# Maxima in two transfers begun half a step sooner, zero fills over the loop, small products behind the query pair

### What does this kernel compute?

```python
q, k, v = (split_heads(h @ W) for W in (Wq, Wk, Wv))          # h: layernorm(x), modulated
cov = einsum('bhsd,bhtd->bhst', q - mean(q), k - mean(k)) / D
scores = cov + var(q)[..., None] * var(k)[..., None, :] / D    # ddof=1
x = x + ga * ((softmax(scores) @ v) @ Wo)
h = layernorm(x) * (1 + cb) + sb
logits = h @ router_w.T + router_b                             # the top 2 of 8 experts
# per expert: its tokens gathered (capacity 256), y = a * (b * sigmoid(b)) @ W_out,
# weighted by the softmax of the two logits and added back to x with gate gb
```

### Which lines change?

The four transfers of a unit's maxima (two halves by two parts, one row each) become two, one for each part, each writing two rows 64 apart; the high part's is issued as soon as ScalarE has written it. TensorE's transpose of the maxima stands half a step earlier (in the middle of step 1 and no longer at its end), as do `split_high` and `split_low`. The zero fill of `choice_rows` is cut from 2 transfers of 1 MB into 4 of half of that, issued in the four units of the second batch; the 2 fills of `slot_rows` go out in units 1 and 2 behind the loads; GpSimd waits for each kind only where it first scatters into it. On TensorE the small jobs `outputs`, `wo` (its first half), `h2T`, `logit` and `place` move from the end of a step to just behind its second `queries`, ahead of the last `keys` and `values`; VectorE's `residual` comes one place earlier.

```diff
@@ -190,7 +190,7 @@
         gate = xn_room[:, 0:2 * FC * CAP].rearrange("p (i s) -> p i s", i=2)
         hid = xn_room[:, 2 * FC * CAP:4 * FC * CAP].rearrange("p (i f s) -> p i f s", i=2, f=FC)
         sq_room = room(sq[:, :, :, :], "iws")
-        FILL = 4 * S
+        FILL = 2 * S
         NCLEAR = 2 * N * E // (P * FILL)
         zeros = sq_room[:, 0:FILL]
         NEMPTY = 2
@@ -231,7 +231,7 @@
         s_c, s_wmod, s_wv, s_wo, s_rw, s_ew = (
             sem(n) for n in ("s_c", "s_wmod", "s_wv", "s_wo", "s_rw", "s_ew"))
         s_wqk = [sem(f"s_w{n}") for n in "qk"]
-        s_clear = sem("s_clear")
+        s_clear, s_zero = sem("s_clear"), sem("s_zero")
         s_store = [sem(f"s_store{b}") for b in range(B)]
         s_load = [sem(f"s_load{g}") for g in range(G)]
         s_mload = [sem(f"s_mload{i}") for i in range(2)]
@@ -296,7 +296,7 @@
-        POST = {(0, 3): "attnT", (1, 0): "wo", (2, 0): "h2T", (2, 2): "logit", (3, 0): "place"}
+        BESIDE_QUERY = {(1, 0): "wo", (2, 0): "h2T", (2, 2): "logit", (3, 0): "place"}
@@ -372,13 +372,15 @@
             def load_max(b, g, i):
-                sp.wait_ge(mpart_ok, b * G + (g + 1))
-                for r in range(2):
-                    for part in range(2):
-                        row = r * HALF_ROWS + MAX_ROW + part
-                        sp.dma_start(q_op[row:row + 1, g, :, :].rearrange("o h s -> o (h s)"),
-                                     max_part[r * PT:(r + 1) * PT, i, part, :]).then_inc(s_mload[i], 16)
-
+                for part, done in enumerate((mpart_hi, mpart_ok)):
+                    sp.wait_ge(done, b * G + (g + 1))
+                    row = MAX_ROW + part
+                    sp.dma_start(q_op[row:row + HALF_ROWS + 1:HALF_ROWS, g, :, :].rearrange("o h s -> o (h s)"),
+                                 max_part[:, i, part, :]).then_inc(s_mload[i], 16)
+
+            assert NEMPTY == 2 and NCLEAR == G
+            empty_v = slot_rows.rearrange("(a p k) r -> a p k r", a=NEMPTY, p=P)
+            zero_v = choice_rows.rearrange("(a p r) e -> a p (r e)", p=P, r=FILL // E)
             for n in range(len(RUNS)):
                 sp.wait_ge(part0_ok[0], n + 1)
                 store_run(0, 0, n, False)
@@ -400,15 +402,6 @@
                         load_max(b, g + 1, (g + 1) % 2)
                     elif b < B - 1:
                         load_max(b + 1, 0, 0)
-                    if (b, g) == (0, 1):
-
-                        sp.wait_ge(empty_ok, 2)
-                        er = slot_rows.rearrange("(a p k) r -> a p k r", a=NEMPTY, p=P)
-                        for a in range(NEMPTY):
-                            sp.dma_start(er[a], empty_rows[:, :, :]).then_inc(s_clear, 16)
-                        zr = choice_rows.rearrange("(a p r) e -> a p (r e)", p=P, r=FILL // E)
-                        for a in range(NCLEAR):
-                            sp.dma_start(zr[a], zeros).then_inc(s_clear, 16)
                     if b < B - 1:
                         if g == 0:
                             sp.wait_ge(s_store[b + 1], 16 * 4 * len(RUNS))
@@ -416,6 +409,11 @@
                             store(b + 2, (g - 2,))
                         sp.wait_ge(key_mm, (b * G + (g + 1)) * (HU * TB))
                         load(b + 1, g)
+                        if b == 0 and g in (1, 2):
+                            sp.wait_ge(empty_ok, 2)
+                            sp.dma_start(empty_v[g - 1], empty_rows[:, :, :]).then_inc(s_clear, 16)
+                        elif b == 1:
+                            sp.dma_start(zero_v[g], zeros).then_inc(s_zero, 16)
                         if b == B - 2 and g > 0:
                             to, of = ((up_sb, w_up.rearrange("n e f -> e n f")), (gt_sb, v_gate.rearrange("n e f -> e n f")),
@@ -568,6 +566,8 @@
                 pool.wait_ge(token_ok, max(1, b))
                 pool.wait_ge(w2_ok, n + 1)
                 pool.wait_ge(dest_ok, n + 1)
+                if b == 0:
+                    pool.wait_ge(s_clear, 16 * NEMPTY)
                 for k in range(2):
                     for t in range(t0, t1):
                         j = k * TB + t
@@ -576,7 +576,6 @@
                             in_=routed[:, b % 2, t, :], in_offset=None,
                             bounds_check=SLOTS - 1, oob_is_err=False).then_inc(s_scat[b % 2], 16)
-            pool.wait_ge(s_clear, 16 * (NEMPTY + NCLEAR))
             def next_values(b, groups):
                 for g in groups:
                     pool.wait_ge(pv_mm, ((b - 1) * G + (g + 1)) * TB)
@@ -596,6 +595,7 @@
                     for job in jobs:
                         step(job)
+            pool.wait_ge(s_zero, 16 * NCLEAR)
             for e in range(NE):
                 pool.wait_ge(slotw_ok, e // EP + 1)
                 pool.wait_ge(dn_ok, e + 1)
@@ -714,7 +714,7 @@
                 act.wait_ge(max_t, u + 1)
                 if u >= 2:
-                    act.wait_ge(s_mload[u % 2], 32 * (u - u % 2))
+                    act.wait_ge(s_mload[u % 2], 16 * (u - u % 2))
                 nc.scalar.activation(max_part[:, u % 2, 0, :], misc[0:HU * TB, 0:P], ACT.Copy).then_inc(mpart_hi, 1)
             split_high(0)
@@ -722,9 +722,9 @@
                 for g in range(G):
                     u = b * G + g
                     for t in range(TB):
-                        if t == 2 and u + 1 < UNITS:
-                            split_high(u + 1)
                         for i, h in enumerate(KEY_ORDER):
+                            if (t, i) == (1, HU - 1) and u + 1 < UNITS:
+                                split_high(u + 1)
                             n = (u * TB + t) * HU + i
                             act.wait_ge(key_mm, n + 1)
                             if u * TB + t >= 2:
@@ -1063,9 +1063,8 @@
             def beside(u, b, g, t, r):
-                if t == 2 and u + 1 < UNITS:
-                    if r == 1:
-                        split_low(u + 1)
+                if (t, r) == (1, 2) and u + 1 < UNITS:
+                    split_low(u + 1)
                 if t == 3 and (g == 0 and b > 0 or g == 3):
                     if r == 0:
                         denominators(u // 2 - 1)
@@ -1074,7 +1073,7 @@
                 if b == 0:
                     return
                 done, now = JOBS[b - 1], (g, t, r)
-                if now == (1, 1, 1):
+                if now == (1, 1, 0):
                     residual(done)
                 elif now == (1, 2, 2):
                     stats_2(done, 0)
@@ -1345,7 +1344,7 @@
                 n, (r, h) = (u * TB + t) * HU + i, divmod(KEY_ORDER[i], HP)
                 if t == 0 and i == 0:
-                    pe.wait_ge(s_mload[u % 2], 64 * (u // 2 + 1))
+                    pe.wait_ge(s_mload[u % 2], 32 * (u // 2 + 1))
                 bank, back = key_bank(n)
                 if back == 0:
                     pe.wait_ge(max_ok, UNITS * PT)
@@ -1382,8 +1381,9 @@
                     last = nc.tensor.transpose(misc[:, t * P:(t + 1) * P], oT[:, t * P:(t + 1) * P], ident[:, :])
                 last.then_inc(out_t, 1)
-            def post_step(job, what):
+            def post_step(job, what, tiles=None):
                 b, n, t0, t1, bank = job
+                t0, t1 = tiles or (t0, t1)
                 if what == "attnT":
                     pe.wait_ge(attn_ok, (b + 1) * G // 2 + n - b)
                     for t in range(t0, t1):
@@ -1394,7 +1394,8 @@
                     pe.wait_ge(attnT_ok, n + 1)
                     for t in range(t0, t1):
                         last = mm(ps[:, bank, t * P:(t + 1) * P], attnT[:, t * P:(t + 1) * P], wo_ga[:, b, :], start=True, stop=True)
-                    last.then_inc(wo_mm, 1)
+                    if t1 == job[3]:
+                        last.then_inc(wo_mm, 1)
                 elif what == "h2T":
                     pe.wait_ge(x1_ok, n + 1)
                     pe.wait_ge(xn2_ok, n + 1)
@@ -1443,6 +1444,35 @@
                     pe.wait_ge(var_ok, B - 1)
                     maxima(0)
+            def next_maxima(u, b, g):
+
+                if u + 1 == UNITS:
+                    return
+                if g == 0 and b > 0:
+                    pe.wait_ge(attn_ok, u // 2 - 1)
+                elif g == 1 and b > 0:
+                    pe.wait_ge(x1_ok, b)
+                elif g == 2 and b > 0:
+                    pe.wait_ge(h2T_ok, b)
+                elif g == 3 and b > 0:
+                    pe.wait_ge(pos_used, b)
+                else:
+                    pe.wait_ge(mpart_ok, u + 1)
+                maxima(u + 1)
+
+            def beside_query(u, b, g, t):
+
+                if (g, t) == (1, 0):
+                    post_step(JOBS[b - 1], "wo", (0, TB // 2))
+                    return
+                if (g, t) == (2, 0):
+                    pe.wait_ge(mpart_ok, u + 1)
+                elif (g, t) == (2, 2):
+                    pe.wait_ge(mpart_ok, u + 2)
+                elif (g, t) == (3, 0):
+                    pe.wait_ge(logit_ok, b)
```

(37 more changed lines are left out.)

### What does the profiler show before the change?

One profiled execution on the slowest core, in us unless ns is written; L12 is line 12 of the kernel. 1 busy time (PEld: TensorE's weight loads), 2 busy tenths in 40 slices (PEclk: granted clock), 3 DMA queues, 4 the chain that ended last, 5 costly groups with the idle time before them and its releaser, 6 DMA issues. The chain is left out here.

```text
span 330.5 us, 6149 instructions
## 1 busy us (share of the span) xinstructions
PE 267.9 (81%) x2162; PEld 119.7 (36%) x2162; DVE 226.4 (68%) x489; ACT 184.6 (56%) x357; POOL 129.6 (39%) x167
## 2 busy tenths in 40 slices
PE   7786879997999989939989985999894977999100
PEld 6442332222324224202323321232322876899100
DVE  4986599997998989927898983889220570244136
ACT  2445518996896897626788854678882220232000
POOL 6208599970056130460023055004045455065600
PEclk9999799999999999976999995899997999999855
DMA  7355015177241005240114526000000000411174
GB/s 200 103 146 175 14 53 166 55 323 229 75 143 54 25 31 164 67 149 1 56 47 137 145 70 189 3 0 3 4 7 17 3 6 11 132 34 38 44 262 127
DMA packets 27398, 29.00 MB, mean 88 GB/s; under 512 B 5415, under 2 KB 21222, under 8 KB 27112
## 3 DMA queue, kind: packets, MB, share of 16 engines
q1 hardware_dynamic: 23528, 24.59, 24.3%
q0 software_dynamic: 1536, 2.05, 2.0%
q10 hardware_dynamic: 2304, 1.97, 1.8%
HBM read 15.12 MB, written 14.52 MB: 90 GB/s over the span
## 5 line engine op out<-in xcount | busy, mean ns | idle before, releaser
L884 DVE TENSOR_REDUCE neg_max<-ps 128x2 f32<-128x1024 f32 x128 | 152.1, 1220 | 27.7 <-PE ps L1340 20.7
L732 ACT ACTIVATE probs<-ps 128x512 f32<-128x512 f32 x256 | 139.1, 596 | 47.6 <-PE ps L1355 32.0
L1355 PE MATMUL ps<-q_op,k_op 56*128 56x512 bf16 x256 | 88.2, 396 | 15.9 <-issue 9.0
L1369 PE MATMUL ps<-probs,v_op 128*32 128x256 f32 x1024 | 85.5, 408 | 4.0 <-issue 2.8
L1340 PE MATMUL ps<-k_op,q_op 54*128 54x512 bf16 x256 | 72.6, 395 | 3.8 <-DVE neg_max L884 2.2
L574 POOL DMA_INDIRECT slot_rows<-routed,dest x32 | 31.7, 990 | 55.3 <-DVE dest L1048 46.8
L1355 PEld LDWEIGHTS ps<-q_op,k_op 56*128 56x128 bf16 x256 | 20.7, 94 | 80.4 <-ACT probs L732 50.9
L1369 PEld LDWEIGHTS ps<-probs,v_op 128*32 128x32 f32 x1024 | 20.8, 110 | 44.0 <-issue 42.0
L1295 PE MATMUL ps<-ident 128*128 128x128 f32 x219 | 29.7, 288 | 4.2 <-issue 1.8
L1295 PEld LDWEIGHTS ps<-ident 128*128 128x128 f32 x219 | 25.9, 148 | 7.1 <-issue 3.7
L539 POOL TENSOR_SCALAR minus_mean<-mv 128x4 f32<-128x4 f32 (+1 forms) x5 | 1.2, 242 | 57.9 <-DVE var_eps L937 57.8
(11 more groups left out here) (167 smaller groups left out, 298.4 us busy)
## 6 DMA issues: line engine op xcount, KB each, us to landing
q_op<-q_stack SPq DMA_DIRECT2D x32, 108.0 KB
k_op<-k_stack SPq DMA_DIRECT2D x32, 108.0 KB
choice_rows<-sq SPq DMA_DIRECT2D x2, 1024.0 KB, 6.6
q_stack<-qk_part SPq DMA_DIRECT2D x4, 384.0 KB, 2.7
k_stack<-qk_part SPq DMA_DIRECT2D x4, 384.0 KB, 2.7
slot_rows<-xn SPq DMA_DIRECT2D x2, 528.0 KB, 3.7
probs<-slot_rows SPq DMA_DIRECT2D x4, 264.0 KB, 3.9
x_sb<-in_L_attn_x SPq DMA_DIRECT2D x4, 256.0 KB, 4.7
```

Source lines behind the costliest of these rows:

```text
L732: nc.scalar.activation(probs[:, t % 2, h, :], ps[:, key_bank(n)[0], :], ACT.Exp).then_inc(exp_ok, 1)
L884: nc.vector.tensor_reduce(out=neg_max[:, n // PT % 2, n % PT:QT:PT], in_=ps[:, bank:bank + 2, :], axis=AX.X, op=ALU.max, negate=True).then ...
L1355: mm(ps[:, bank, :], k_op[rows, g, h, t * P:(t + 1) * P], q_op[rows, g, h, :], start=True, stop=True).then_inc(key_mm, 1)
L1369: last = mm(ps[32 * h:32 * h + 32, PV_BANK, cols], v_op[:, g, t, h, :], probs[:, t % 2, h, cols], start=(t == 0 and u % 2 == 0 and piece = ...
```

### How fast was the old version?

| | before |
|---|---|
| time, median of 3 (us) | 330.51 |
| lowest to highest (us) | 329.48 to 338.99 |
| the profiled execution: its time / span (us) | 332.29 / 330.5 |
| TensorE products busy | 267.9 us (81%) |
| VectorE busy | 226.4 us (68%) |
| ScalarE busy | 184.6 us (56%) |
| GpSimd busy | 129.6 us (39%) |
| mean granted TensorE clock | 0.93 |

### What was predicted before the run?

The prediction took TensorE and VectorE as nearly full in the attention loop; 330.5 us less 10.2 for two stalls and 1 for fills gives about 319, plus 1 for a remnant of one stall: 320 us, range 315.5 to 328.

### Faster or slower?

Run time went up by 1.6%.

| | before | changed |
|---|---|---|
| median (us) | 331.9 (10 runs) | 338.26 (10 runs) |
| lowest to highest (us) | 329.48 to 338.99 | 333.82 to 341.27 |
| ratio, 95% interval | | 1.0165 [1.0114, 1.0216] |
| the profiled execution: its time / span (us) | 332.29 / 330.5 | 344.14 / 342.4 |
| TensorE products busy | 267.9 us | 281.7 us |

The changed kernel is 1.65% slower, about 5.5 us, where 10.5 us of gain were forecast. A ratio compares only the executions within 1.5% of the fastest of the same kernel, so it is not quite the quotient of the medians. Its profiled execution lies some 6 us above its own median (the clock stayed at half speed for another 6.8 us at the start of the loop, in unit 0, and for 6.8 us more in unit 12), so it is compared unit by unit and not by its span.

What follows compares the result with a forecast made beforehand.

Steps and rivals of the forecast that it cites:

- The first key product of the next unit waits for its maxima: Attention loop, where maxima are 18.39 and 17.94 us apart: TensorE's first key product was said to wait for late maxima.
- The last issue ends 2.8 us sooner, so both stalls go, 10.2 us of gain: SyncE's maxima transfers, fewer and earlier, would end before the first scatter; about 3 us missing per stall, 10.2 us at most.
- The fills are worth about 1 us, as they no longer stand in front of the loads: Zero fills ahead of the second unit's loads: moving their megabytes away was to gain about 1 us more.
- The small jobs fill a wait, worth perhaps a microsecond; TensorE's earlier waits for VectorE may take it back: TensorE jobs behind the query pair: fill a wait for exponentials, perhaps 1 us; earlier waits for VectorE's masks and places may cancel it.
- The strongest way to a slower kernel: Three later batches: TensorE's waits for VectorE lower the clock, some 5 us each, one stall stays; 338 us; over 2% slower: 0.08.

### Why was the prediction wrong?

The forecast was 320 us (315.5 to 328); the kernel took 338.26 us, against 331.9 before. The forecast laid two stalls to late maxima, which did not cause them, and it gave the moved TensorE jobs a price of about nothing. So the gain did not come, and the moved jobs made the kernel slower: alone they lengthen nine of the 16 units (a unit is one group of four heads in one batch) by 4.0 us.

**"The first key product of the next unit waits for its maxima": wrong, and the step that failed.** The two stretches of lost time were seen rightly (a distance of 18 us between the maxima of successive units, where 13 us is usual), and so was the half clock behind them. Their cause was taken from what stood near them in the queue, four small transfers and the scatters, without looking at the key product that does the waiting. In the trace of the kernel before that product of unit 8 starts at 139.02, 1.2 us behind the end of the transfers' issue, while the exponential that it releases comes at 143.50. So the transfers had landed, and the product ended late. The value products ahead of it, which wait for no maxima, were signalled as late, at 143.42 for a start at 138.45. With most of the scatters left out the product starts the same 3.84 us behind the start of the maxima's issue, and its exponential follows 0.42 us later.

**"The last issue ends 2.8 us sooner, so both stalls go, 10.2 us of gain": did not happen.** In the changed kernel's trace the maxima of unit 8 are complete at 137.98 and the first key product starts at 142.43, and yet the two pairs of units with the stalls, 7 and 8, 11 and 12, take 32.63 and 35.38 us (32.32 and 31.34 before). The cause is GpSimd's indirect scatters of routed tokens: with those of batches 0 to 2 left out the kernel before took 309.54 us in place of 331.23, its pairs 23.5 and 23.8 us, with the clock at full speed. With scatters of 16 bytes a row in place of 528 it took 333.21 us (332.68 before), and with plain transfers of the full rows from the same queue to consecutive rows 312.83 us. So it is neither the bytes nor the queue but the indirect form, and the change left that alone. The term was also too small: the sum had 10.2 us for both stalls, and without the scatters the two pairs are 8.8 and 7.6 us shorter. It had set the first distance, 18.39 us, against 13.08 us for the next, which began at half clock; without the scatters these two are 10.22 and 12.45 us. A wait for maxima does show once the scatters are plain transfers, 1.3 us at the first key product of unit 12; it is not the stall.

**"The fills are worth about 1 us, as they no longer stand in front of the loads": right in sign, mis-sized.** Unit 2 fell from 12.26 to 10.43 us, 1.8 us. What the fills had held up was the maxima: in the kernel before those of unit 3 landed 3.0 us behind the end of their issue, and TensorE idled 1.98 us for them; in the changed kernel they landed 1.1 us behind it and TensorE did not wait. So the wait that the forecast put at the stalls was real at this place, and the change took it away.

**"The small jobs fill a wait, worth perhaps a microsecond; TensorE's earlier waits for VectorE may take it back": wrong in sign, and in what would take it back.** This is the main cause of the slowdown. The jobs now stand ahead of a step's fourth key product, which ScalarE needs next, where they had stood behind it and the value products, under ScalarE's running exponentials. In one step the key product slipped behind 0.66 us of transposes and ScalarE idled 0.53 us. Over the eight units that no scatter touches, the changed kernel is 4.6 us longer (98.70 against 94.14). The jobs moved alone give 3.1 of it, the rest of the change with the jobs put back gives 1.5, of which the maxima taken half a step earlier are a part; how large a part is open. By total time the moved jobs alone measured 1.0102 [0.9987, 1.0216], and the change without them 1.0044 [0.9968, 1.012].

**The strongest way to a slower kernel** was put as idle stretches that let the clock fall in three batches, 338 us. The time came out near that (338.26 us) by coincidence and by another road: the eight units outside the stalls, longer by up to 1.0 us each, kept a clock of 1.00.

The account: 4.6 us in the eight units, 0.9 in unit 15 and 0.4 in units 0 and 1 (10.34 and 10.10 with the jobs put back, against 10.03 and 10.01), less 1.8 in unit 2, gives 4.1 us; measured are 1.65% of 331.9, 5.5 us, with an interval of 3.8 to 7.2. What may be left, about 1.5 us, would lie in the stretches with scatters, where a pair of units takes 31.2 to 35.4 us in the traces that have stalls, and where the changed kernel's trace is 4.3 us over that of before. That share is not settled: no run timed it alone. Unit 0 of that trace is longer by another 2.7 us, part of it at half clock; neither the kernel with the jobs moved alone nor the one with them put back shows this.

### What carries over to other kernels?

Before a transfer is blamed for a stall, look at the instruction that waits for it: if it has started, the transfer was in time, and what is late is the work itself or its completion. Here the small jobs were cheap behind the product that the next engine needs; put ahead of it, 0.66 us of them became 0.53 us of that engine's idle time, though the producing engine had waits to spare. And look at what runs on GpSimd across a stretch in which another engine's instructions end late: here, leaving it out for one run told what the reading of the queues had not.

### What did the runs show of the hardware?

- Eight indirect scatters in a row from GpSimd (1.28 us apart) go with TensorE products that are signalled up to 4 us late (a product started at 139.02 and 0.39 us long, at 143.45). Leaving out 24 of them took 21.7 us off 331.2, 16.3 of it in two pairs of units, though nothing in the loop reads what they write. A row of 16 bytes hurt as much as one of 528 (31.24 and 31.79 us for the two pairs, against 32.32 and 31.34), and plain transfers hurt the first pair not at all (23.53 us) and the second by 1.8 us (25.62 against 23.79). By which path the indirect form reaches TensorE was not tried.
- Behind each of the two stalls the granted clock was 0.5 (1.2 GHz) for 10.24 us before the change. In the changed kernel it was 17.1 us in unit 12, the longest of all; TensorE was 100% busy in the row from 210 to 220 us.
- Four transfers of one row of maxima each took 2.66 us of SyncE, two transfers of two rows each 1.06 us, for the same bytes.
- Small transfers landed late behind large ones: with 3 MB of fills and then loads issued ahead of them, the maxima of unit 3 (four transfers of 2 KB) landed 3.0 us behind the end of their issue, where 1.1 us is usual.
